# Moving the sums that follow the accumulating transfers from GpSimd to VectorE

**Profile.** The page is one execution under the profiler, slowest core; times in us unless marked ns, Lnnn a source line. Parts: engine busy times, 40 slices in busy tenths (PEclk is TensorE's granted clock), DMA queues, the critical chain, the costliest instruction groups (busy, mean ns, idle before and its releaser), DMA issues.

```text
span 1435.9 us, 22684 instructions
## 1 busy us (share of the span) xinstructions
PE 1307.8 (91%) x6420; PEld 1044.4 (73%) x6420; DVE 1038.4 (72%) x2952; ACT 958.8 (67%) x3093; POOL 1004.5 (70%) x988
## 2 busy tenths in 40 slices
PE   4189998999989998999999999899989999999996
PEld 3157776877777776787778777777767877788775
DVE  2069887678885887858876788858878587867870
ACT  1047876578774886758765787747867586766881
POOL 7777887867688768876787676877688545544561
PEclk9589999999999999999999999999999999999998
DMA  6145554453654355445455536543564355535441
GB/s 216 23 106 124 109 117 111 103 114 71 143 116 95 86 113 136 105 87 110 100 118 114 114 72 141 123 94 83 113 137 106 84 106 125 120 82 118 86 80 30
DMA packets 66105, 151.84 MB, mean 106 GB/s; under 512 B 17788, under 2 KB 23172, under 8 KB 65178
## 3 DMA queue, kind: packets, MB, share of 16 engines
q0 software_dynamic: 28416, 86.47, 32.3%
q1 hardware_dynamic: 37564, 63.93, 15.8%
HBM read 10.22 MB, written 0.00 MB: 7 GB/s over the span
## 4 chain that ended last, share of the span: by engine, by line
PE 73%; DMA 7%; POOL 6%; issue 5%; DVE 4%; ACT 4%; SPq 1%; DVEq 0%; POOLq 0%; ACTq 0%
PE part L638 18%; PE part L642 16%; PE part L639 16%; PE ps_top L661 5%; DMA terms<-terms 4%; POOL gathered L283 4%; DVE terms L537 3%; PE ps_x L621 3%; PE ps_misc L652 3%; PE ps_x L618 3%; PE ps_x L619 3%; ACT terms L400 2%; PE ps_top L673 2%; DMA x_shifted<-x 1%; POOL terms L311 1%
## 5 line engine op out<-in xcount | busy, mean ns | idle before, releaser
L400 ACT ACTIVATE terms<-part,x_t 128x128 f32<-128x128 f32 x2560 | 699.2, 391 | 322.4 <-PE part L642 307.9
L537 DVE SCALAR_TENSOR_TENSOR terms<-part,x_t,terms 128x128 f32<-128x128 f32 x2304 | 636.0, 341 | 223.8 <-PE part L642 218.5
L638 PE MATMUL part<-w_hi,x_hi 128*128 128x512 f32 (+1 forms) x1280 | 524.9, 410 | 11.1 <-DVE terms L537 8.3
L642 PE MATMUL part<-w_hi,x_lo 128*128 128x512 f32 (+1 forms) x1280 | 501.8, 392 | 0.0
L639 PE MATMUL part<-w_lo,x_hi 128*128 128x512 f32 (+1 forms) x1280 | 501.3, 392 | 0.0
L283 POOL DMA_INDIRECT gathered<-in_tbl,ids x312 | 350.9, 1125 | 89.0 <-issue 82.1
L302 POOL TENSOR_TENSOR terms<-terms 128x640 f32<-128x640 f32 x128 | 216.0, 1688 | 255.3 <-DMA terms<-terms 254.0
L638 PEld LDWEIGHTS part<-w_hi,x_hi 128*128 128x128 f32 x1280 | 243.8, 190 | 91.8 <-DVE terms L537 37.2
L642 PEld LDWEIGHTS part<-w_hi,x_lo 128*128 128x128 f32 x1280 | 243.2, 190 | 52.9 <-DVE x_lo L514 0.3
L639 PEld LDWEIGHTS part<-w_lo,x_hi 128*128 128x128 f32 x1280 | 244.6, 191 | 43.5
L501 DVE TENSOR_TENSOR prods<-x_shifted,x 117x512 f32<-117x512 f32 (+1 forms) x224 | 176.3, 787 | 63.2 <-DMA x_shifted<-x 63.1
(11 more groups left out here) (55 smaller groups left out, 922.7 us busy)
## 6 DMA issues: line engine op xcount, KB each, us to landing
terms<-terms POOLq DMA_DIRECT2D x128, 640.0 KB, 8.5
x_shifted<-x SPq DMA_DIRECT2D x640, 78.0 KB
gathered<-in_tbl,ids POOLq DMA_INDIRECT x312
x<-x SPq DMA_DIRECT2D x14, 312.0 KB
pair_sums<-in_w SPq DMA_DIRECT2D x1, 2496.0 KB, 9.7
w<-in_w SPq DMA_DIRECT2D x1, 2496.0 KB, 15.9
wt<-in_wt SPq DMA_DIRECT2D x1, 768.0 KB, 17.3
wt<-in_wt SPq DMA_DIRECT2D x1, 512.0 KB, 12.9
```

The costliest lines, as they stand in the source:

```text
L400: ins = act.activation(terms[p][q][:, (begin + k) % TERMS, :], part[:, k * H:(k + 1) * H], ACT.Copy, scale=x0_t[n % 2][:, 2 * p + q, j:j + 1])
L537: dve.scalar_tensor_tensor(out=total, in0=parts[group_of(n, p, c, q) % PARTS][:, k * H:(k + 1) * H], scalar=x0_t[n % 2][:, 2 * p + q, j:j ...
L638: pe.matmul(out, hi, w1_hi[:, f, :], start=True, stop=False)
L642: pe.matmul(out, lo, w1_hi[:, f, :], start=False, stop=True).then_inc(s_part, 1)
```

**Starting point.**

| what | value |
|---|---|
| median of 3 runs | 1437.58 us (1432.92 to 1437.67) |
| the profiled execution's own time | 1437.68 us |
| its span in the trace | 1435.9 us |
| TensorE matmul busy | 1307.8 us, 91% |
| VectorE busy | 1038.4 us, 72% |
| GpSimd busy | 1004.5 us, 70% |
| ScalarE busy | 958.8 us, 67% |
| granted TensorE clock, mean | 0.969 of full speed |

**Computes.**

```
e  = stack([tbl_f[ids[:, f]] for f in range(39)], axis=1)        # 1024 x 39 x 16, f32
Xi = e
for W, b in (W0, b0), (W1, b1), (W2, b2):                        # H = 128 each
    Xi = einsum('hjk,bjd,bkd->bhd', W.reshape(H, 39, Fi), e, Xi) + b[None, :, None]
    res.append(Xi.sum(axis=2))
h = concatenate(res + [dense_ctx], axis=1)                       # 1024 x 400
h = relu(h @ W_top1 + b_top1)                                    # 512
h = relu(h @ W_top2 + b_top2)                                    # 256
y = h @ W_top3                                                   # 1024 x 1
```

**Modification.** The four additions per tile and pair leave GpSimd's stream and go into VectorE's, after the odd step before: for the first pair of a block at steps 14, 16 and 18 of the same block, for the second at steps 4, 6 and 8 of the next; those of the last block's second pair stand behind the loop. The waits of each addition stay as they were. GpSimd's gathers keep their order and now have no additions between them.

```diff
-            def sums(n, p):                     # GpSimd
-                k = 6 * (PAIRS * n + p)
-                for q, x in enumerate(terms[p]):
-                    pool.wait_ge(s_fold[p][q], 16 * (n + 1))
-                    pool.tensor_tensor(x[:, 0:5, :], x[:, 0:5, :], x[:, 5:10, :], ALU.add).then_inc(s_tree, 1)
...
                 if n:
                     fold(n - 1, 1)
-                fetch(n, slice(0, 3))
-                if n:
-                    sums(n - 1, 1)
-                fetch(n, slice(3, 5))
+                fetch(n, slice(0, 5))
                 fold(n, 0)
-                fetch(n, slice(5, 8))
-                sums(n, 0)
-                fetch(n, slice(8, None))
+                fetch(n, slice(5, None))
                 if n + 1 < NB:
                     spread_blocks(n + 1)
             fold(NB - 1, 1)
-            sums(NB - 1, 1)
...
+            def add_five(n, p):                 # VectorE
+                for q, x in enumerate(terms[p]):
+                    dve.wait_ge(s_fold[p][q], 16 * (n + 1))
+                    dve.tensor_tensor(x[:, 0:5, :], x[:, 0:5, :], x[:, 5:10, :], ALU.add).then_inc(s_tree, 1)
+
+            def add_two(n, p):
+                for q, x in enumerate(terms[p]):
+                    dve.wait_ge(s_tree, tree(n, p) + 1 + q)
+                    dve.tensor_tensor(x[:, 0:2, :], x[:, 0:2, :], x[:, 2:4, :], ALU.add).then_inc(s_tree, 1)
+
+            def add_total(n, p):
+                c = DVE_CHUNKS[-1]
+                total = TERMS + n % 2
+                for q, x in enumerate(terms[p]):
+                    dve.wait_ge(s_tree, tree(n, p) + 3 + q)
+                    dve.wait_ge(s_acc, acc_count(n, p, c, len(FIELDS[c]) - 1, q))
+                    dve.tensor_tensor(x[:, 0:2, :], x[:, 0:2, :], x[:, 4:total + 1:total - 4, :],
+                                      ALU.add).then_inc(s_tree, 1)
+
+            def add_last(n, p):
+                for q, x in enumerate(terms[p]):
+                    dve.wait_ge(s_tree, tree(n, p) + 5 + q)
+                    dve.tensor_tensor(x[:, 0, :], x[:, 0, :], x[:, 1, :], ALU.add).then_inc(s_x2, 1)
...
                     if c in DVE_CHUNKS:
                         add_terms(n, p, c)
+                    if s == 14:
+                        add_five(n, 0)
+                    if s == 16:
+                        add_two(n, 0)
+                        add_total(n, 0)
+                    if s == 18:
+                        add_last(n, 0)
+                    if s == 4 and n:
+                        add_five(n - 1, 1)
+                    if s == 6 and n:
+                        add_two(n - 1, 1)
+                        add_total(n - 1, 1)
+                    if s == 8 and n:
+                        add_last(n - 1, 1)
...
+            add_five(NB - 1, 1)
+            add_two(NB - 1, 1)
+            add_total(NB - 1, 1)
+            add_last(NB - 1, 1)
```

More of the change, by code:

```diff
@@ L296, in fold @@
                     pool.dma_start(x[:, 0:HALF, :], x[:, HALF:TERMS, :], accum_op=ALU.add).then_inc(s_fold[p][q], 16)
-            def sums(n, p):
-                k = 6 * (PAIRS * n + p)
-                for q, x in enumerate(terms[p]):
-                    pool.wait_ge(s_fold[p][q], 16 * (n + 1))
-                    pool.tensor_tensor(x[:, 0:5, :], x[:, 0:5, :], x[:, 5:10, :], ALU.add).then_inc(s_tree, 1)
[L303 to L315, removed]
             def spread_blocks(m):
@@ L540, in add_terms, with tree @@
                             op0=ALU.mult, op1=ALU.add).then_inc(s_acc, 1)
+            def tree(n, p):
+                return 6 * (PAIRS * n + p)
+            def add_five(n, p):
[18 more added lines that the diff above has]
+                    dve.tensor_tensor(x[:, 0, :], x[:, 0, :], x[:, 1, :], ALU.add).then_inc(s_x2, 1)
             dve.memset(dense[:], 0.0).then_inc(s_zeroed, 1)
```

**Effect.** New time over old: 1.0307, so slower.

The changed kernel took 1483.14 us (1480.84 to 1485.22, 4 runs) against 1437.62 us: 1.0307 times as long, 95% interval 1.0277 to 1.0337. The profiled execution took 1480.84 us, its span is 1479.1 us.

What follows compares the result with a forecast made beforehand. It took TensorE, 91% busy, to set the pace with VectorE close behind; 70 us of cost, less 23 returned and some more absorbed, made about +35. It predicted 1472 us, 80% between 1412 and 1518, chance 0.70 slower.

Steps and rivals of the forecast that it cites:

- VectorE would stand about 3 us at step 4 for the second tile's transfer: At step 4, VectorE waits about 3 us for the second pair's second tile, with TensorE's banks full behind it.
- some 3 us in each of the 24 blocks without last layers: In blocks without last layers, standing plus 1 us net of additions costs some 3 us each, 70 us over 24.
- The additions cost 210 us of VectorE, and up to 96 return: On VectorE, 16 additions a block cost 6.5 us, 210 in all; ending collisions with GpSimd returns up to 96 us.
- 23 us return at TensorE's wait for GpSimd's sum and in the tail: TensorE's 18.1 us of waiting for GpSimd's last sum go, and the tail shortens by about 5 us.
- 70 us of cost less 23 and some more absorbed, +35: Whole kernel: 70 us over 24 blocks, less 23 returned at waits and tail and some more absorbed, about +35 us.
- the part called absorbed: In the net sum, some further part of the 70 us was to be absorbed; no size of its own was given.
- The other side: Freed GpSimd issues transfers early enough to land before VectorE asks; additions vanish in its slack, about 1412 us; faster: chance 0.22.

**Why the prediction was right in its direction and mechanism, and what it mis-sized.**

The main cause of the slowdown is where one addition was put: VectorE asks at step 4 for the second tile's transfer of the pair before, 2.7 to 4.7 us before it has landed in the third and fourth block of a group, and can't reach TensorE's full banks behind that wait. With that one addition moved from step 4 to step 6, all else as changed, the kernel took 1416.8 us instead of 1483.1, and 1443.7 for the kernel before beside it (ratio 0.9817).

- **VectorE would stand about 3 us at step 4 for the second tile's transfer, with the banks full behind it.** Right. It stood 2.7 to 4.7 us in every third and fourth block of a group but the last group's fourth, and TensorE stood 2.1 to 4.6 us behind it. With the second pair's additions four steps later the time fell to 1418.7 us, with its transfers cut to one row of ten to 1398.3 us.
- **That would cost some 3 us in each of the 24 blocks without last layers.** Wrong in the count and in the shape. The last layers run in the first and second block of a group, from the second group on, so 18 blocks have none, and VectorE stood 2.7 us and more in 15 of them, third and fourth blocks. Eight third blocks grew by 4.0 us each (36.13 to 40.14), as much as the prediction's two terms together, 3 us of standing and 1 us of additions, of which it carried 3. The sum agrees by chance: in the third block read VectorE was busy 3.95 us longer and stood 2.96, and used up some 3.2 us of pauses that it had before. The fourth grew by only 0.75 us, the first by 0.7, the second by 0.1: the prediction had not seen that the fourth block before already had a stop, of 2.6 us at step 13.
- **The additions cost 210 us of VectorE, and up to 96 return, as its two-input operations no longer wait for GpSimd's.** Measured: 232.8 us, and 57 returned: products and low parts were busy 365.1 us before and 155.8 + 152.0 = 307.8 after. Both terms were off in the working. Its own sizes, 0.8, 0.4, 0.4 and 0.25 us for each of two tiles, make 3.7 us a pair and not 3.3, so 237 in all; and the 0.6 us set for a product or low part stood below the 0.68 us of its row, by which 60 us return. The mechanism is what the prediction saw, a low part of 2.31 us beside a GpSimd addition of 1.59, where 0.68 is usual: low parts fell from 866 to 679 ns on average, while the multiply-adds from PSUM took 341 ns before and after. The Trainium skill, SBUF — State Buffer, section Who interferes with whom, states that a VectorE instruction with two SBUF inputs contends with a GpSimd instruction that reads SBUF, and that with at most one SBUF input, outside the two-port modes, it does not. The traces agree with both halves.
- **23 us return at TensorE's wait for GpSimd's sum and in the tail.** This step failed, by its size. With the additions cut to one column and the second pair's moved four steps later, the kernel took 1397.1 us, so 40.5 us had been there to win (about 45 against the 1441.9 us of the kernel before beside it); most of it lies in the fourth blocks, 41.42 us before and 36.61 there. The wait row of 18.1 us was read as the whole price; a second one, up to 2.6 us at a time and 21.4 us in all, was recorded as issue time though it ended with GpSimd's last sum, and in four of the six fourth blocks where it stood 2.6 us the granted clock fell to half with it. With the additions whole and the second pair's four steps later, the fourth block had no stop of TensorE over 1 us and took 37.2 us. The tail gave 1.1 us and not 5, from the last store of embedding values to the end (67.5 to 66.4).
- **Net: 70 us of cost less 23 and some more absorbed, +35.** It was +45.5: 64.4 us for the early place, 21.6 for the additions when none stands ahead of its data, and 40.5 returned. Cost and return were both sized too small, and no row stood behind the part called absorbed; that the total came within 11 us of the measured 1483.1 was luck in that respect.
- **The other side: if the transfers land before VectorE asks, the additions vanish in its slack, about 1412 us.** The condition did not hold for the second pair: the transfers can't leave before ScalarE's last terms of step 18 are there, however idle GpSimd is (it waited 355.7 us for those terms). Where the additions were moved behind the landing, or the transfers shortened, the time came to 1398 to 1419 us. The order of GpSimd's own stream holds the transfers too: in the chain read after the change, ScalarE's last terms ended at 723.62 us, but GpSimd first waited for the next block's embedding values and multiplied them (`spread_blocks`, 1.59 us), and issued at 725.44. What an issue ahead of that product would give was not tested.

The two costs feed each other. The early place costs 64.4 us with the additions at full width and 36.1 with them cut to a column. With them cut, VectorE waited as long for the second pair's transfers (60.2 us against 61.3) but TensorE behind it for 47.6 us and not 81.9: the time that VectorE needs for additions is the time in which it would catch up. In a third block of the changed kernel of 40.25 us it was busy for 36.34 and stood 2.96 for the transfer, so it sets the pace there; before, it was busy for 32.39 of 36.54.

**What to carry to other kernels.**

When work moves to another in-order engine, price its wait before its time: ask when the data is there and what stands behind the wait in that engine's stream. A block that VectorE fills for 36.2 of 36.9 us lost 0.6 us to sixteen additions placed behind their data, and one placed ahead of it cost 3.2 us in a third block (40.14 against 36.90) and 3.3 in a fourth. Before a removed wait is priced, look for its other rows and at the granted clock after it: here the row that named the wait held 18.1 of 40.5 us.

**What the runs showed of the hardware.**

Unforeseen was the price of a stop of TensorE. After a stand of 4.02 us in the changed kernel the granted clock was 0.50 for the 4 us after TensorE resumed, and 0.76 over the next four; after a stand of 2.62 us in the kernel before it was 0.51 over 6 us. It does not follow each time: of the six fourth blocks of the kernel before that stood 2.6 us at step 13, two kept a clock of 1.00 and took 39.8 us, one had 3.4 us at 0.50 and took 41.3, and three had 6.8 us and took 42.0 to 42.6. Nor does it cost each time: the changed kernel's third blocks between the first and the last took 40.1 to 40.4 us, with 3.4 us at 0.50 or with none; VectorE, busy or standing for the transfer but for under 1 us, set their pace. In the kernel with the second pair's additions four steps later the fourth block shown had no such stop, and the clock was 1.00 through all of its 36.94 us.

Of a pair's two transfers, 640 KB each and issued one right behind the other by GpSimd, the second landed 12.55 us after its issue in the chain read after the change, and the first was there at least 5.5 us earlier, so the second tile is the one to ask for later.
